# The gate's bias moves from a TensorE product to VectorE's read of the bank, and tanh from four calls to two

## The chip, the cores and the metric

The kernel runs on one core of one Trainium2 chip. The metric is the device time of one execution in microseconds (us); the figure for a kernel is the median of its timed runs. Before the change it is 1723.68 us (three runs, 1722.9 to 1724.15 us).

## The reference, cut to what matters

Sixteen batches of 512 tokens with 256 features go through one layer: masked attention with a gate, then a mixture of experts. Both have a residual. The change touches only the gate; the experts follow unchanged.

```python
xn = layernorm(x)
q, k, v = xn @ Wq.T, xn @ Wk.T, xn @ Wv.T              # 8 heads of 32
attn = softmax(where(adj != 0, q @ k.T / sqrt(32), -inf))
c = attn @ v                                            # 512 x 256 a batch
gate = sigmoid(concatenate([c, xn], axis=2) @ Wg.T + bg)    # bg: 256 values
x1 = x + gate * xn + (1 - gate) * c
x2 = x1 + experts(layernorm(x1))                        # top 2 of 8, and a shared one
```

The kernel writes the sigmoid with tanh: gate = (1 + tanh(s / 2)) / 2, where s is the sum with the bias. So x1 = x + c + (xn - c) * (1 + tanh(s / 2)) / 2.

## The kernel before, in words

**Work in slots.** The attention phase is written as periods b = -1 ... 17, one for each batch in the steady state, of 32 slots p = 0 ... 31. Every engine has a function `at(b, p)` that issues its part of slot p in a fixed order; there is no planner. Engines run ahead of or behind one another only as semaphores let them. In period b a slot works on one attention tile n of batch b (128 queries by 512 keys of one head) and on pieces of the batches b + 1 (normalising, transposing, Q and K) and b - 1 (gate, residual, second normalisation), which fill the slots by the table `UNIT_AT`.

**The tile's way through the engines.** In slot p TensorE multiplies the scores of tile p into one of two banks S (L532). VectorE scales and masks them, finds the row maximum and writes pf (L916, one custom instruction). ScalarE takes exp one slot later (L677). TensorE transposes the tile three slots after its scores (L543), into one of two banks T. The tile is copied to pt another slot later: by ScalarE (L665), or for the tiles 14 and 22 of a period by VectorE (L908). Every eight tiles TensorE multiplies pt by V (L576, a run of 32 products, in slots 4, 12, 20 and 28).

- TensorE's scores of tile n wait until VectorE has finished tile n - 2, since there are two banks S.
- TensorE's transposes of tile n wait for its exp, and until tile n - 2 has been copied out of its bank T.
- The run L576 in slot 20 waits for the copies up to tile 15, the run in slot 28 for those up to tile 23.

**The units beside the tiles.** The other products go through three rotating banks G: a unit waits until the third unit before it has been freed. `g_free` counts freed units in the order of the table, whichever engine frees them. Z0 to Z3 (slots 14 to 17) are the gate's four quarters of 128 tokens: 128 x 256 sums each. P0 and P1 (slots 18, 19) transpose the next batch's xn; ScalarE reads each in the slot after (L605), VectorE the remainder a slot later (L769). Q0 (22, 23) and K0 (24, 25) follow. X0 and X1 (29, 30) transpose the second normalisation xn2, which GpSimd writes (L1062) after VectorE's statistics, and VectorE copies them out (L785).

**A quarter Z, before.** TensorE opens the bank with a product of `pick2` (two rows of ones, the rest zero) and `bg2` (the bias as a high and a low part in two rows), line 486, and then adds twelve products: two halves of the features, three products for each operand's high and low parts, for xn and for c. ScalarE, one slot later, reads the bank and writes z = tanh(bank / 2) (L615); this frees the bank.

```python
pe.matmul(o[:, 0:D], pick2[:, :], bg2[:, :], start=True, stop=False)                       # 486
act.activation(z[:, k, :], o[:, 0:D], ACT.Tanh, scale=0.5).then_inc(g_free, 1)             # 615
```

**After the quarters.** VectorE works on halves (two quarters, 128 x 512): `gate` (L964, diff = (1 + z) * diff), `x1` (L969, x1 = diff / 2 + x1) and `stat2` (L804, statistics of x1), in slots 17, 18, 19 for the first half and 19, 20, 21 for the second, then `var2` in slot 23 (L810, L812). Within a slot VectorE issues: its copy of a tile to pt, the tile's L916, what it has to read of finished units, the normalising of c (slots 23 and 7), and last these steps.

**Start and end.** Before period 0 VectorE runs `prepare()`, which builds constants, among them `bgh` and `bg2`; the first tile stands behind it in VectorE's queue. The periods 16 and 17 have no attention tiles and run between the blocks of the experts (`seam`). The quarters run in the periods 1 to 16, 64 in all, of which the last four beside the experts.

Of the kernel before, what the change touches and what calls it, by code (L numbers as in the profile page):

```python
# [6 lines left out]
P = 128  # L7
F32 = mybir.dt.float32
F32R = mybir.dt.float32r
# [16 lines left out]
           "Z3": 17, "P0": 18, "P1": 19, "Q0": 22, "K0": 24, "X0": 29, "X1": 30}  # L26
HALVES = "QKV"

ACT_AT = {"exp": 5}
TURNED_BY_VECTOR = (14, 22)  # L30
DVE_AT = {"choose": 3, "mark": 4, "weigh": 6, "place": 14, "stat": 12, "var": 12, "bias0": 4, "bias1": 16, "gate": (17, 19),
          "x1": (18, 20), "stat2": (19, 21), "var2": 23}
POOL_AT = {"diff": 8, "x1": 10, "rstd": 12, "xn": 13, "rstd2": 24, "xn2": 25}
SCATTER_AT = {16 + j: j for j in range(8)}

# [37 lines left out]
def attention_phase(nc, sems, held, banks, x, adj, wqkv, wgate, bg, router_w, xn_dram, x1_dram, xt2_dram, xg_dram,  # L73
# [26 lines left out]
    if True:  # L100
# [45 lines left out]
        wg_h = sb("wg_h", [P, 2 * KF, D], F32R)  # L146
        wg_l = sb("wg_l", [P, 2 * KF, D], F32R)
        bgt = sb("bgt", [P, D])
        bgh = sb("bgh", [P, D], F32R)
        bg2 = sb("bg2", [P, D], F32R)  # L150
        pick2 = sb("pick2", [P, P], F32R)
        rw = sb("rw", [P, KF, E])
        rw_wide = sb("rw_wide", [P, KF, DK])
        lgt = sb("lgt", [P, P])
# [65 lines left out]
        s_lo = sem("s_lo")  # L220
        s_half = sem("s_half")
        s_pick = sem("s_pick")
        s_halves = sem("s_halves")
        s_gap = sem("s_gap")

# [204 lines left out]
        def tensor(pe):  # L430
# [13 lines left out]
            def do_unit(b, par, name, piece, end):  # L444
# [16 lines left out]
                if name[0] == "P":  # L461
                    pe.wait_ge(s_xn, B * NT + NT)
                    last = turn(o, xn, k)
                elif name[0] in "QK":
                    if first(b):
                        pe.wait_ge(s_lo, piece + 1)
                    if k == 0:
                        pe.wait_ge(g_free, unit(b, f"P{piece}") + 1)
                    xs = s if k == 0 else 1 - s
                    c0 = (D if name[0] == "K" else 0) + P * k  # L470
                    last = split(o[:, :], wqkv_h[:, piece, c0:c0 + P], wqkv_l[:, piece, c0:c0 + P],
                                 xt_h[xs][:, piece, :], xt_l[xs][:, piece, :], piece == 0, piece == KF - 1)
                elif name[0] == "V":
                    i = 2 * k + piece
                    for kf in range(KF):
                        last = split(o[:, D * piece:D * piece + D], xt_h[1 - s][:, kf, P * i:P * i + P],
                                     xt_l[1 - s][:, kf, P * i:P * i + P], wqkv_h[:, kf, 2 * D:],
                                     wqkv_l[:, kf, 2 * D:], kf == 0, kf == KF - 1)
                elif name[0] == "C":
                    pe.wait_ge(s_norm, A * 2 + 2)  # L480
                    last = turn(o, c_tok, k)
                elif name[0] == "Z":
                    if isinstance(b, int) and b == 1:
                        pe.wait_ge(s_set, 7)
                    tok = slice(P * k, P * k + P)
                    pe.matmul(o[:, 0:D], pick2[:, :], bg2[:, :], start=True, stop=False)
                    for kf in range(KF):
                        split(o[:, 0:D], xt_h[s][:, kf, tok], xt_l[s][:, kf, tok],
                              wg_h[:, KF + kf, :], wg_l[:, KF + kf, :], False, False)
                    for kf in range(KF):  # L490
                        pe.wait_ge(g_free, unit(b, f"C{kf}") + 1)
                        last = split(o[:, 0:D], ct_h[:, kf, tok], ct_l[:, kf, tok],
                                     wg_h[:, kf, :], wg_l[:, kf, :], False, kf == KF - 1)
                elif name[0] == "X":
                    pe.wait_ge(s_xn2, A * NT + NT)
                    last = turn(o, xn2, k)
# [94 lines left out]
        def scalar(act):  # L591
# [4 lines left out]
            def evacuate(b, par, name):  # L596
# [1 line left out]
                o = bank(b, name)  # L598
                k = int(name[1])
                act.wait_ge(g_full, unit(b, name) + 1)  # L600
                if name[0] in "ZLM":
                    act.wait_ge(g_free, unit(b, name))
                if name[0] == "P":

# [1 line left out]
                elif name[0] in "QK":  # L606
# [2 lines left out]
                        for h in range(GRP * k, GRP * k + GRP):  # L609
                            act.wait_ge(s_ref[h], (B - k) * 48)  # L610
                    act.activation(qk[:, k, QH if name[0] == "Q" else KH, :], o[:, :], ACT.Copy).then_inc(g_hi, 1)
                elif name[0] == "Z":

                    act.wait_ge(s_st, A * 32)
                    act.activation(z[:, k, :], o[:, 0:D], ACT.Tanh, scale=0.5).then_inc(g_free, 1)  # L615
                elif name[0] == "C":

                    act.activation(ct_h[:, k, :], o[:, :], ACT.Copy).then_inc(g_hi, 1)
# [8 lines left out]
            def pass_by(b, name):  # L627
# [5 lines left out]
                    act.wait_ge(g_free, unit(b, name))  # L633
                act.nop().then_inc(g_hi if name in HI else g_free, 1)

            def second_choice(A):

                act.wait_ge(s_rt, A * RT + RT_DL)
                act.activation(el[:, :], dl[:, :], ACT.Exp).then_inc(s_el, 1)

            def at(b, p):
# [6 lines left out]
                if first(b) and p == UNIT_AT["P1"] + 2:  # L648
                    act.activation(wg_h[:, :, :], x1[:, :, :], ACT.Copy).then_inc(s_set, 1)
                for name in ["L0"] if b > NB and p == 0 else [] if b > NB and p == 1 else done(b, p - 1):  # L650
                    if name[0] in "RVX":
                        pass
                    elif has(b, name, att, pre, post):
                        evacuate(b, par, name)
                    else:
                        pass_by(b, name)
                eb, ep, was = behind(b, p, EVAC, att)
                if was and ep not in TURNED_BY_VECTOR:

# [41 lines left out]
        def vector(dve):  # L701
            zf = z[:, :, :].rearrange("p i d -> p (i d)")
            df = diff[:, :, :].rearrange("p i d -> p (i d)")

            dve.memset(f32(pick2[:, :]), 0.0).then_inc(s_pick, 1)
            dve.wait_ge(s_pick, 1)
            dve.memset(f32(pick2[0:2, :]), 1.0).then_inc(s_set, 1)
            dve.memset(rw_wide[:, :, :], 0.0).then_inc(s_pick, 1)

            def split_qkv(k):  # L710

                dve.wait_ge(s_set, 2 + k)
                dve.tensor_tensor(wqkv_l[:, k, :], (df if k else zf)[:, 0:3 * D], f32(wqkv_h[:, k, :]),
                                  ALU.subtract).then_inc(s_lo, 1)

            def prepare():
# [6 lines left out]
                dve.wait_ge(s_rt0, 3)  # L723
                dve.tensor_scalar(start_e[:, :], iota_e[:, :], float(region), None, ALU.mult).then_inc(s_rt0, 1)

                dve.tensor_copy(bgh[:, :], bgt[:, :]).then_inc(s_set, 1)
                dve.wait_ge(s_pick, 2)
                dve.tensor_copy(rw_wide[:, :, 0:E], rw[:, :, :]).then_inc(s_pick, 1)
                dve.wait_ge(s_set, 5)
                dve.tensor_tensor(wg_l[:, :, :], x1[:, :, :], f32(wg_h[:, :, :]), ALU.subtract).then_inc(s_lo, 1)  # L730
                dve.tensor_tensor(bg2[:, :], bgt[:, :], f32(bgh[:, :]), ALU.subtract).then_inc(s_lo, 1)
                dve.wait_ge(s_lo, 4)
                dve.tensor_copy(bg2[0:1, :], bgh[0:1, :]).then_inc(s_lo, 1)
                dve.wait_ge(s_lo, 5)
                dve.wait_ge(s_rt0, 4)
                dve.wait_ge(s_pick, 3)
                dve.nop().then_inc(s_set, 2)

            def scores_mask(b, par, k):
# [18 lines left out]
            def low(b, par, name):  # L758
# [16 lines left out]
                elif name[0] == "V":  # L775

                    if not isinstance(b, int) or b >= 1:
                        dve.wait_ge(pv, b * 4)
                        dve.nop().then_inc(s_held_dve, 1)
                    dve.tensor_copy(v[:, 2 * k:2 * k + 2, :, :].rearrange("p i h d -> p (i h) d"),  # L780
                                    o[:, :].rearrange("p (j d) -> p j d", d=DK)).then_inc(g_free, 1)
                elif name[0] == "X":
                    dve.wait_ge(s_mix, A * 4 + 3)
                    dve.nop().then_inc(s_held_dve, 1)
# [109 lines left out]
            def at(b, p):  # L894
# [27 lines left out]
                    elif name[0] in "PQKC" or (name == "R0" and not late(b)):  # L922
                        skip(b, name)
                for name in done(b, p - 1):
                    if name[0] in "VX" and has(b, name, att, pre, post):
                        low(b, par, name)
                    elif name[0] in "VX":
# [30 lines left out]
                for half in range(2):  # L958
                    hs = slice(half * NT * D // 2, (half + 1) * NT * D // 2)
                    if post and p == DVE_AT["gate"][half]:  # L960

                        dve.wait_ge(g_free, unit(b, "Z3" if half else "Z1") + 1)
                        dve.wait_ge(s_d, A * 2 + 2)
                        dve.scalar_tensor_tensor(out=df[:, hs], in0=zf[:, hs], scalar=1.0, in1=df[:, hs],  # L964
                                                 op0=ALU.add, op1=ALU.mult).then_inc(s_mix, 1)
# [937 lines left out]
```

## Time and profile before

| what | value |
|---|---|
| median of three runs | 1723.68 us |
| the profiled execution's own time | 1724.81 us |
| its span, first to last instruction | 1723.1 us |
| TensorE matmul busy | 1679.2 us, 97% |
| VectorE busy | 1294.6 us, 75% |
| ScalarE busy | 1085.8 us, 63% |
| GpSimd busy | 666.9 us, 39% |
| instructions | 35527 |

The attention phase takes about the first 830 us and the experts the rest, with some of each beside the other at the seam. Busy time counts from the start of an instruction to its end; neighbours in the pipelines overlap by some tens of nanoseconds, so the step from one start to the next is shorter than a duration. An engine that is 97% busy can still be waiting in short gaps that lie inside these overlaps.

### The profile page before, as it was taken

The numbers are of one execution on the slowest core, as the hardware profiler recorded it, in microseconds if no ns is written. First come the engines' busy times: TensorE is split into PE (matmuls) and PEld (weight loads), VectorE is DVE, ScalarE is ACT, GpSimd is POOL, SyncE is SP. The second block draws the span as 40 slices with busy tenths as digits, with TensorE's granted clock in tenths as the row PEclk, the third lists the DMA queues.
The fourth block names the chain that finished last, engine by engine and source line by source line (L and its number), as shares of the span: only waits on it lengthen the run. The fifth ranks groups of instructions, "written<-read, shape, count | busy, mean of one in ns | idle before, by whom it ended". The sixth has DMA issues, their size and how long they took to land.

```text
span 1723.1 us, 35527 instructions
## 1 busy us (share of the span) xinstructions
PE 1679.2 (97%) x12185; PEld 1417.9 (82%) x12185; DVE 1294.6 (75%) x3220; ACT 1085.8 (63%) x2477; POOL 666.9 (39%) x512
## 2 busy tenths in 40 slices
PE   5999999999999999999999999999999999999997
PEld 4778888777887877887788888888898889888986
DVE  5688888888888888888555554777878787878784
ACT  4898888989888898988534333344444444434443
POOL 0146554456645445663331000034333443343334
PEclk9999999999999999999999999999999999999999
DMA  7355566656556665556333345587977786888773
GB/s 192 102 148 154 165 176 173 180 161 169 157 169 175 170 181 165 164 153 177 100 134 111 110 150 197 147 178 144 164 171 172 163 165 151 172 174 174 142 165 41
DMA packets 228081, 269.50 MB, mean 156 GB/s; under 512 B 107200, under 2 KB 184384, under 8 KB 222912
## 3 DMA queue, kind: packets, MB, share of 16 engines
q1 hardware_dynamic: 201312, 231.31, 50.2%
q0 software_dynamic: 26592, 35.93, 11.2%
q8 instruction: 99, 1.62, 0.4%
q14 instruction: 78, 0.64, 0.1%
HBM read 123.38 MB, written 74.86 MB: 115 GB/s over the span
## 4 chain that ended last, share of the span: by engine, by line
PE 45%; issue 1%; DVE 1%; DMA 1%; POOL 1%; ACT 1%; POOLq 0%; DVEq 0%; ACTq 0%
PE bank L1418 15%; PE bank L1420 15%; PE bank L1419 15%; DMA out_x<-yb,ix 1%; POOL out_x L1292 1%; DVE am L1587 0%; DVE wh L1547 0%; ACT ah L1513 0%; DVE xl L1578 0%; ACT yb L1501 0%; DVE al L1590 0%; ACT xh L1487 0%; PE bank L441 0%; DVE wa L1617 0%; PE bank L502 0%
## 5 line engine op out<-in xcount | busy, mean ns | idle before, releaser
L916 DVE CUSTOM_DVE_ANT_0 pf<-bank,bias_q 128x512 f32<-128x512 f32 x512 | 348.9, 687 | 130.2 <-PE bank L532 125.5
L1292 POOL DMA_INDIRECT out_x<-yb,ix x142 | 237.1, 1670 | 536.0 <-ACT yb L1501 409.9
L1513 ACT ACTIVATE ah<-am 128x512 fp32r<-128x512 f32 (+1 forms) x220 | 133.0, 605 | 424.7 <-DVE am L1587 424.7
L677 ACT ACTIVATE pf<-pf,nmax 128x512 f32<-128x512 f32 x512 | 373.7, 730 | 21.2 <-DVE nmax L916 21.2
L1418 PE MATMUL bank<-xh,wh 128*128 128x512 f32 (+1 forms) x880 | 334.4, 380 | 1.5 <-ACT pt L665 0.9
L1420 PE MATMUL bank<-xh,wl 128*128 128x512 f32 (+1 forms) x880 | 332.6, 378 | 0.0
L1419 PE MATMUL bank<-xl,wh 128*128 128x512 f32 (+1 forms) x880 | 332.5, 378 | 0.0
L543 PE MATMUL bank<-ident,pf 128*128 128x128 f32 x2048 | 312.6, 275 | 8.2 <-DVE pt L908 4.2
L543 PEld LDWEIGHTS bank<-ident,pf 128*128 128x128 f32 x2048 | 251.8, 141 | 64.6 <-issue 21.4
L665 ACT ACTIVATE pt<-bank 128x512 f32<-128x512 f32 x480 | 288.0, 600 | 10.3 <-PE bank L543 8.6
L1590 DVE TENSOR_TENSOR al<-am,ah 128x512 fp32r<-128x512 f32 (+1 forms) x220 | 146.7, 667 | 147.6 <-ACT ah L1513 147.6
L532 PE MATMUL bank<-stack 96*128 96x512 f32 x512 | 234.4, 458 | 5.8 <-DVE nmax L916 5.0
L1418 PE MATMUL bank<-wh,ah 128*128 128x256 f32 x824 | 232.6, 282 | 1.5 <-issue 1.5
L1420 PE MATMUL bank<-wh,al 128*128 128x256 f32 x824 | 232.6, 282 | 0.0
L1419 PE MATMUL bank<-wl,ah 128*128 128x256 f32 x824 | 232.6, 282 | 0.0
L1587 DVE TENSOR_TENSOR am<-sg,bank 128x512 f32<-128x512 f32 (+1 forms) x220 | 142.7, 649 | 81.6 <-PE bank L1420 78.0
L1418 PEld LDWEIGHTS bank<-xh,wh 128*128 128x128 f32 x880 | 165.5, 188 | 36.8 <-issue 3.8
L1420 PEld LDWEIGHTS bank<-xh,wl 128*128 128x128 f32 x880 | 165.3, 188 | 32.4
L1419 PEld LDWEIGHTS bank<-xl,wh 128*128 128x128 f32 x880 | 165.4, 188 | 29.8
L1017 POOL DMA_INDIRECT xg_dram<-xs,idx x128 | 132.9, 1038 | 107.8 <-DVE idx L892 60.9
L1511 ACT ACTIVATE sg<-bank 128x512 f32<-128x512 f32 (+1 forms) x220 | 124.2, 565 | 77.3 <-PE bank L1420 75.7
L1418 PEld LDWEIGHTS bank<-wh,ah 128*128 128x128 f32 x824 | 157.0, 190 | 3.6 <-issue 1.6
(209 smaller groups left out, 3050.6 us busy)
## 6 DMA issues: line engine op xcount, KB each, us to landing
raw<-in_w_all SPq DMA_DIRECT2D x39, 1536.0 KB, 7.5
stack<-qk SPq DMA_DIRECT2D x384, 128.0 KB, 2.4
adj_i<-in_adj SPq DMA_DIRECT2D x32, 512.0 KB, 4.7
xn<-in_x SPq DMA_DIRECT2D x16, 512.0 KB, 6.2
xn_dram<-xn SPq DMA_DIRECT2D x16, 512.0 KB, 2.9
xp<-in_x SPq DMA_DIRECT2D x16, 512.0 KB, 7.0
xnp<-xn_dram SPq DMA_DIRECT2D x16, 512.0 KB, 7.9
x_dram<-x SPq DMA_DIRECT2D x16, 512.0 KB, 3.2
```

What stands on the lines that cost most here:

```text
L532: pe.matmul(S[p % 2][:, :], stack[0:SR, hd, 0, P * tq:P * tq + P], stack[0:SR, hd, 1, :], start=True, stop=True).then_inc(s_full, 1)
L543: last = pe.transpose(T[ep % 2][:, P * kt:P * kt + P], pf[ep % RING][:, P * kt:P * kt + P], ident[:, :])
L665: act.activation(pt[r][:, j, :, P * (tq % 2):P * (tq % 2) + P], T[ep % 2][:, :].rearrange("p (k q) -> p k q", q=P), ACT.Copy).then_inc(t_f ...
L677: act.activation(pf[i][:, :], pf[i][:, :], ACT.Exp, bias=nmax[:, i:i + 1], scale=-1.0, accum_out=den[:, g, tq, j:j + 1]).then_inc(p_exp, 1)
L916: dve.tensor_tensor_reduce(pf[r][:, :], S[p % 2][:, :], bias_q[1 - par][:, tq, :], -SCALE, -3.0 * MASKED, ALU.add, ALU.min, nmax[:, r:r + ...
L1292: pool.indirect_dma_start(out=out, out_offset=bass.IndirectOffsetOnAxis(ap=ix[n % RING][:, i:i + 1], axis=0), in_=yb[s][:, i, :], in_offse ...
L1418: pe.matmul(out_, lh, rh, start=first, stop=False)
L1419: pe.matmul(out_, lh, rl, start=False, stop=False)
L1420: return pe.matmul(out_, ll, rh, start=False, stop=last)
L1513: act.activation(ah[s][:, m, 0:cols], am[m % 2][:, 0:cols], ACT.Copy).then_inc(s_ah, 1)
L1587: dve.tensor_tensor(am[m % 2][:, 0:cols], sg[m % 2][:, 0:cols], UB[m % 2][:, 0:cols], ALU.mult).then_inc(s_am, 1)
L1590: dve.tensor_tensor(al[s][:, m, 0:cols], am[m % 2][:, 0:cols], f32(ah[s][:, m, 0:cols]), ALU.subtract).then_inc(s_al, 1)
```

## The change: what it does

TensorE's product of `pick2` and `bg2` goes, and with it the constants that it needed. VectorE reads each quarter out of its bank in the slot after the product, adds the bias (which lies in `bgt` as a row repeated on all 128 partitions) and writes z; this frees the bank. ScalarE takes tanh in place over two quarters (128 x 512) at a time, in slots 17 and 19, after it has read the units of that slot and before its copy to pt. VectorE's steps gate, x1 and stat2 each move one slot later. The gate waits for the tanh through a new semaphore.

```diff
-ACT_AT = {"exp": 5}
+ACT_AT = {"exp": 5, "tanh": (17, 19)}
-DVE_AT = {..., "gate": (17, 19), "x1": (18, 20), "stat2": (19, 21), "var2": 23}
+DVE_AT = {..., "gate": (18, 20), "x1": (19, 21), "stat2": (20, 22), "var2": 23}
...
 # TensorE, a unit Z
-                    pe.matmul(o[:, 0:D], pick2[:, :], bg2[:, :], start=True, stop=False)
...
-                              wg_h[:, KF + kf, :], wg_l[:, KF + kf, :], False, False)
+                              wg_h[:, KF + kf, :], wg_l[:, KF + kf, :], kf == 0, False)
...
 # ScalarE
-                elif name[0] == "Z":
-
-                    act.wait_ge(s_st, A * 32)
-                    act.activation(z[:, k, :], o[:, 0:D], ACT.Tanh, scale=0.5).then_inc(g_free, 1)
...
+            def gates(b, half):
+
+                hs = slice(half * NT * D // 2, (half + 1) * NT * D // 2)
+                act.wait_ge(g_free, unit(b, "Z3" if half else "Z1") + 1)
+                act.activation(zf[:, hs], zf[:, hs], ACT.Tanh, scale=0.5).then_inc(s_tanh, 1)
...
+                if post and p in ACT_AT["tanh"]:
+                    gates(b, ACT_AT["tanh"].index(p))
...
 # VectorE, constants
-            dve.memset(f32(pick2[:, :]), 0.0).then_inc(s_pick, 1)
-            dve.wait_ge(s_pick, 1)
-            dve.memset(f32(pick2[0:2, :]), 1.0).then_inc(s_set, 1)
...
-                dve.tensor_copy(bgh[:, :], bgt[:, :]).then_inc(s_set, 1)
...
-                dve.tensor_tensor(bg2[:, :], bgt[:, :], f32(bgh[:, :]), ALU.subtract).then_inc(s_lo, 1)
-                dve.wait_ge(s_lo, 4)
-                dve.tensor_copy(bg2[0:1, :], bgh[0:1, :]).then_inc(s_lo, 1)
...
 # VectorE, reading units
+                elif name[0] == "Z":
+                    dve.wait_ge(s_st, A * 32)
+                    dve.nop().then_inc(s_held_dve, 1)
+                    dve.tensor_tensor(z[:, k, :], o[:, 0:D], bgt[:, :], ALU.add).then_inc(g_free, 1)
...
-                        dve.wait_ge(g_free, unit(b, "Z3" if half else "Z1") + 1)
+                        dve.wait_ge(s_tanh, A * 2 + half + 1)
```

## Rows read from the trace of the kernel before

**Rows 1.** A stretch: length, busy us of PE, PEld, DVE, ACT, POOL; clock, DMA, GB/s.
```profile
468.00:515.00 47.00, 46.80 (x427) 38.34 (x427) 38.46 (x124) 41.82 (x105) 24.00 (x21) 1.00 0.63 180
```
**Rows 2.** Waits from 92 to 840 us: engine, line, released by, total us, times, longest.
```profile
DVE pf L916 <- PE bank L532: 107.0, 153, 2.1
...
PE bank L543 <- DVE pt L908: 4.0, 15, 0.7
```
**Rows 3.** Line 486 over the whole span, then TensorE's timeline (start, us) around one quarter.
```profile
L486 PE MATMUL bank<-bg,pick x64: 281/364/384, 92.8 to 865.0; 128*128 128x256 f32 x64
...
397.49 0.36 PE L486 MATMUL bank<-bg,pick 128*128 128x256 f32 x1
397.69 0.28 PE L435 MATMUL bank<-wg_h,xt_h 128*128 128x256 f32 x1
397.81 0.28 PE L436 MATMUL bank<-wg_l,xt_h 128*128 128x256 f32 x1
```
**Rows 4.** VectorE's timeline, slots 18 to 26 of one period: start, us, instruction, [idle before].
```profile
454.57 0.69 DVE L916 CUSTOM_DVE_ANT_0 pf<-bank,bias_q 128x512 f32<-128x512 f32 x1 [0.31 <-PE bank L532]
...
455.19 0.69 DVE L969 SCALAR_TENSOR_TENSOR x<-diff,x 128x512 f32<-128x512 f32 x1
455.79 0.68 DVE L916 CUSTOM_DVE_ANT_0 pf<-bank,bias_q 128x512 f32<-128x512 f32 x1
...
458.87 0.73 DVE L969 SCALAR_TENSOR_TENSOR x<-diff,x 128x512 f32<-128x512 f32 x1
459.63 0.69 DVE L916 CUSTOM_DVE_ANT_0 pf<-bank,bias_q 128x512 f32<-128x512 f32 x1
...
466.09 0.68 DVE L908 COPY pt<-bank 128x512 f32<-128x512 f32 x1
```
**Rows 5.** TensorE's timeline, slots 18 to 28 of the same period.
```profile
453.96 0.40 PE L532 MATMUL bank<-stack 96*128 96x512 f32 x1
...
454.63 0.60 PE L441 MATMUL bank<-ident,xn 128*128 128x128 f32 x4
454.98 0.48 PE L532 MATMUL bank<-stack 96*128 96x512 f32 x1
455.30 0.60 PE L543 MATMUL bank<-ident,pf 128*128 128x128 f32 x4
...
456.50 0.63 PE L543 MATMUL bank<-ident,pf 128*128 128x128 f32 x4
...
458.92 0.50 PE L532 MATMUL bank<-stack 96*128 96x512 f32 x1
...
466.92 0.63 PE L543 MATMUL bank<-ident,pf 128*128 128x128 f32 x4 [0.22 <-DVE pt L908]
467.43 0.51 PE L532 MATMUL bank<-stack 96*128 96x512 f32 x1
467.87 0.63 PE L543 MATMUL bank<-ident,pf 128*128 128x128 f32 x4
```
**Rows 6.** ScalarE's timeline, slots 19 and 20 of the same period.
```profile
455.26 0.60 ACT L605 ACTIVATE xt_h<-bank 128x512 fp32r<-128x512 f32 x1
455.76 0.59 ACT L665 ACTIVATE pt<-bank 128x512 f32<-128x512 f32 x1
456.24 0.72 ACT L677 ACTIVATE pf<-pf,nmax 128x512 f32<-128x512 f32 x1
456.85 0.20 ACT L677 ACTIVATION_READ_ACCUMULATOR pf<-pf,nmax 128x1 f32 x1
```
**Rows 7.** VectorE's timeline before the first tile.
```profile
27.45 0.42 DVE L731 TENSOR_TENSOR bg<-bgt,bgh 128x256 fp32r<-128x256 f32 x1
...
28.55 0.69 DVE L916 CUSTOM_DVE_ANT_0 pf<-bank,bias_q 128x512 f32<-128x512 f32 x1 [0.36 <-DVE bg L733]
```
**Rows 8.** GpSimd's timeline, then TensorE's X0, slots 25 to 29 of the same period.
```profile
465.58 4.84 POOL L1062 TENSOR_SCALAR xn<-x,mv,rstd 128x256 f32<-128x256 f32 x4 [0.24 <-POOL rstd L1054]
...
471.07 0.60 PE L441 MATMUL bank<-ident,xn 128*128 128x128 f32 x4
```

More of the change, by code:

```diff
@@ L27 @@
 HALVES = "QKV"
-ACT_AT = {"exp": 5}
+ACT_AT = {"exp": 5, "tanh": (17, 19)}
 TURNED_BY_VECTOR = (14, 22)
-DVE_AT = {"choose": 3, "mark": 4, "weigh": 6, "place": 14, "stat": 12, "var": 12, "bias0": 4, "bias1": 16, "gate": (17, 19),
-          "x1": (18, 20), "stat2": (19, 21), "var2": 23}
+DVE_AT = {"choose": 3, "mark": 4, "weigh": 6, "place": 14, "stat": 12, "var": 12, "bias0": 4, "bias1": 16, "gate": (18, 20),
+          "x1": (19, 21), "stat2": (20, 22), "var2": 23}
 POOL_AT = {"diff": 8, "x1": 10, "rstd": 12, "xn": 13, "rstd2": 24, "xn2": 25}
@@ L148, in attention_phase @@
         bgt = sb("bgt", [P, D])
-        bgh = sb("bgh", [P, D], F32R)
-        bg2 = sb("bg2", [P, D], F32R)
-        pick2 = sb("pick2", [P, P], F32R)
         rw = sb("rw", [P, KF, E])
@@ L222, in attention_phase @@
         s_pick = sem("s_pick")
+        s_tanh = sem("s_tanh")
         s_halves = sem("s_halves")
@@ L483, in do_unit @@
                     if isinstance(b, int) and b == 1:
-                        pe.wait_ge(s_set, 7)
+                        pe.wait_ge(s_set, 5)
                     tok = slice(P * k, P * k + P)
-                    pe.matmul(o[:, 0:D], pick2[:, :], bg2[:, :], start=True, stop=False)
                     for kf in range(KF):
                         split(o[:, 0:D], xt_h[s][:, kf, tok], xt_l[s][:, kf, tok],
-                              wg_h[:, KF + kf, :], wg_l[:, KF + kf, :], False, False)
+                              wg_h[:, KF + kf, :], wg_l[:, KF + kf, :], kf == 0, False)
                     for kf in range(KF):
@@ L600, in evacuate @@
                 act.wait_ge(g_full, unit(b, name) + 1)
-                if name[0] in "ZLM":
+                if name[0] in "LM":
                     act.wait_ge(g_free, unit(b, name))
@@ L650, in at @@
                 for name in ["L0"] if b > NB and p == 0 else [] if b > NB and p == 1 else done(b, p - 1):
-                    if name[0] in "RVX":
+                    if name[0] in "RVXZ":
                         pass
@@ L703, in vector @@
             df = diff[:, :, :].rearrange("p i d -> p (i d)")
-            dve.memset(f32(pick2[:, :]), 0.0).then_inc(s_pick, 1)
-            dve.wait_ge(s_pick, 1)
-            dve.memset(f32(pick2[0:2, :]), 1.0).then_inc(s_set, 1)
             dve.memset(rw_wide[:, :, :], 0.0).then_inc(s_pick, 1)
             def split_qkv(k):
-                dve.wait_ge(s_set, 2 + k)
+                dve.wait_ge(s_set, 1 + k)
                 dve.tensor_tensor(wqkv_l[:, k, :], (df if k else zf)[:, 0:3 * D], f32(wqkv_h[:, k, :]),
@@ L724, in prepare @@
                 dve.tensor_scalar(start_e[:, :], iota_e[:, :], float(region), None, ALU.mult).then_inc(s_rt0, 1)
-                dve.tensor_copy(bgh[:, :], bgt[:, :]).then_inc(s_set, 1)
-                dve.wait_ge(s_pick, 2)
-                dve.tensor_copy(rw_wide[:, :, 0:E], rw[:, :, :]).then_inc(s_pick, 1)
-                dve.wait_ge(s_set, 5)
-                dve.tensor_tensor(wg_l[:, :, :], x1[:, :, :], f32(wg_h[:, :, :]), ALU.subtract).then_inc(s_lo, 1)
-                dve.tensor_tensor(bg2[:, :], bgt[:, :], f32(bgh[:, :]), ALU.subtract).then_inc(s_lo, 1)
-                dve.wait_ge(s_lo, 4)
-                dve.tensor_copy(bg2[0:1, :], bgh[0:1, :]).then_inc(s_lo, 1)
-                dve.wait_ge(s_lo, 5)
-                dve.wait_ge(s_rt0, 4)
-                dve.wait_ge(s_pick, 3)
+                dve.wait_ge(s_pick, 1)
+                dve.tensor_copy(rw_wide[:, :, 0:E], rw[:, :, :]).then_inc(s_pick, 1)
+                dve.wait_ge(s_set, 3)
+                dve.tensor_tensor(wg_l[:, :, :], x1[:, :, :], f32(wg_h[:, :, :]), ALU.subtract).then_inc(s_lo, 1)
+                dve.wait_ge(s_lo, 3)
+                dve.wait_ge(s_rt0, 4)
+                dve.wait_ge(s_pick, 2)
                 dve.nop().then_inc(s_set, 2)
@@ L924, in at @@
                 for name in done(b, p - 1):
-                    if name[0] in "VX" and has(b, name, att, pre, post):
+                    if name[0] in "VXZ" and has(b, name, att, pre, post):
                         low(b, par, name)
-                    elif name[0] in "VX":
+                    elif name[0] in "VXZ":
                         skip(b, name)
```

## The prediction

> **What bounds the kernel now.** I read the busy time by stretch first. In a stretch of the attention phase TensorE is busy for 46.80 of 47 us, ScalarE for 41.82 and VectorE for 38.46, at a granted clock of 1.00 [rows 1]. That makes TensorE the bound on average, but its records overlap, so short waits hide in that figure. The table of waits says where: VectorE waits for TensorE's scores 153 times for 107.0 us, and TensorE waits for VectorE's copy of a tile to pt 15 times for 4.0 us, once in each of the 15 periods with quarters and tiles [rows 2]. So within a period the lead changes hands. I then laid the three timelines of one period side by side. In the quarters' slots 14 to 17 TensorE leads: in slot 18 VectorE still idles 0.31 us until the scores issued at 453.96 let it start at 454.57 [rows 4, 5]. From there no idle time stands before VectorE until its copy at 466.09, and TensorE's transposes at 466.92 wait 0.22 us for that copy [rows 4, 5]. The reader should see two handovers in between. TensorE's transposes in slot 20 start at 456.50, 0.74 us after ScalarE's copy to pt began at 455.76 [rows 5, 6]; ScalarE was there no earlier because it had first to read P0, which TensorE had only begun at 454.63. And the tile step of slot 21 at 459.63 comes 0.71 us after its scores at 458.92, while the step before it on VectorE, 458.87 to 459.63, is 0.76 us for an instruction that elsewhere takes 0.60 (455.19 to 455.79): here VectorE was ready some 0.16 us before TensorE [rows 4, 5].
>
> **The change, part by part.**
>
> *TensorE.* One product of 256 columns goes from each quarter. The first product behind a group of transposes takes 0.20 us to the next start, the ones after it 0.12 (397.49, 397.69, 397.81) [rows 3]. Another product becomes the first one, so 0.12 us is saved, not the 364 ns of the record, which overlaps its neighbours. That is 0.48 us a period and 7.7 us for all 64.
>
> *Constants.* Between 27.45 and 28.55 us VectorE builds bg2 while the first tile stands behind it; 0.36 us of this is the wait behind whatever comes last, so 0.74 us goes [rows 7]. All later work hangs on that tile, so I count it whole; the bounds are 0 and 0.74.
>
> *VectorE's four additions.* The trace has no addition of 128 x 256 from a bank. The nearest row is the subtraction of that shape at 0.42 us [rows 7], less the 0.09 by which neighbours overlap (0.69 us long, 0.60 from start to start [rows 4]): 0.33 us. Bounds are 0 and the 0.60 of the double width. They wait for a quarter that TensorE finished before the scores of VectorE's current tile, so the wait is over when VectorE arrives. Those in slots 15 to 17 fall into idle time like the 0.31 us before slot 18, and in slot 17 the gate's 0.60 leaves. Without that cover they would cost up to 3 x 0.33 us a period. The bank of a quarter comes free in the slot after it, as before; Q0, the third unit after Z3, needs its bank four slots after Z3's addition.
>
> *VectorE's steps, one slot later.* In slots 18 to 20 one addition and one gate come in and one x1 (458.87) goes behind slot 21's tile step. Gate and x1 count 0.60 each, so 0.33 us is added up to there, on a start that is 0.48 us earlier. VectorE would be at slot 21 0.15 us earlier than now; TensorE decides that step, as it does now. Behind slot 21's tile step the moved x1 adds 0.60 us, and nothing leaves before the copy of tile 22 in slot 26 (stat2 only goes from slot 21 to 22). Either bound of the addition's cost leaves this sum as it is: at 0.60 VectorE comes 0.12 us later than now, within its lead of 0.16.
>
> *ScalarE's tanh in place.* Each tanh of a half must be at least as long as a copy of that size, 0.48 us from start to start, and at most the exp's 0.61 us up to its accumulator's read (456.24 to 456.85) [rows 6]. I take 0.55, between the two, as nothing in the trace decides. The first, in slot 17, stands where ScalarE waited for a quarter before, and costs nothing. The second, in slot 19, stands between P0's read and the copy of tile 15, and it waits for Z3's addition, which ends at about 454.57 - 0.48 + 0.62 + 0.42 = 455.13. P0's read starts 0.48 earlier, at 454.78, and takes 0.50 (455.26 to 455.76), so tanh starts at 455.28 without waiting, and the copy at 455.83 in place of 455.76. Queued behind it are that copy and an exp; behind the copy stands TensorE, whose transposes come at 456.57 in place of 456.50. So the 0.48 us that the quarters saved is gone in slot 20, and 0.07 more.
>
> The Trainium skill ("ScalarE: Activation LUTs", section "What ACT_TABLE_LOAD costs") gives an activation with immediate scale and bias 186 ns and 0.833 ns an element, and an overlap of 93 ns: an estimate of 0.52 us for this one. No row has the operation; by that figure the sum below would be 0.4 us smaller.
>
> *The sum.* The tile step of slot 21 comes 0.07 later and the copy of tile 22 comes 0.07 + 0.60 = 0.67 us later, and with it the transposes at 466.92. Something returns at once: the next transposes started 0.44 us behind their scores (467.43, 467.87) where an unhindered pair takes 0.32 (454.98, 455.30) [rows 5], so 0.12 us of waiting for ScalarE is swallowed. That leaves 0.55 us a period, with bounds of 0.48 and 0.73 (tanh at either end; the 0.12 not returned). GpSimd's xn2 ends at 465.58 + 4.84 = 470.42 and X0 starts at 471.07 [rows 8]; the statistics ahead of it come 0.67 later and X0 itself 0.55, so 0.53 of the 0.65 us between them remains. The periods 1 to 15 add 15 x 0.55 = 8.25 us. The last four quarters stand between expert blocks with no tiles: 0.48 us saved. With the start, 8.25 - 0.74 - 0.48 = +7.0 us. The profiled execution's 1724.81 becomes 1731.8; on the median of the runs, which is 1.1 us lower, 1730.7 us. By its bounds alone (0.48 without any help, 0.73 with neither start nor end) the case spans 1729.7 to 1734.6 us; I allow it 1727.5 to 1735.
>
> **The rivals.** A difference of 0.2%, 3.4 us, is about what a measurement of this kernel can tell from no change.
>
> *Faster: TensorE's saving goes through.* For it: TensorE is the busiest engine, and VectorE has 107.0 us of waiting for scores [rows 2]. Against it: that room is not where the work goes; the copy of tile 22 is already late in every period. It decides at that copy: it must start no later than 466.09 - 0.48 in this period's time, which needs some 1.1 us less work on VectorE behind slot 18 than I count. The time would be 1723.68 - 7.7 - 0.74 = 1715.2 us. The Trainium skill ("Perfetto Trace Analysis", section "Identifying Performance Opportunities") says to relieve the most contended engine, which would mean this; the same page adds that the engine can change from regime to regime, which is what the timeline shows. Chance 0.14.
>
> *The same: the tanh does not hold slot 20.* If ScalarE gets through slot 19 in time (P0 read sooner, or the wait for tile 15's copy softer than I read it), the run in slot 20 comes 0.48 earlier and VectorE decides slot 21, at 459.63 - 0.16 + 0.33 - 0.48 = 459.32, 0.31 earlier; the copy of tile 22 is then 0.60 - 0.31 = 0.29 late, and 0.17 us a period remains: 15 x 0.17 - 1.2 = +1.3, 1725.0 us. Chance 0.14.
>
> *Slower still: GpSimd becomes the bound.* If the statistics slip so far that the 0.65 us before X0 is used up, TensorE waits there too. At 0.3 us a period beyond the forecast that is 15 x 0.3 = 4.5 us, 1735.2 us. It decides from 0.53 us of further delay of var2. Against it: no row has TensorE waiting for xn2 now. Chance 0.10.
>
> **How the numbers follow.** The forecast has the remaining 0.62. The predicted time is its 1730.7 us. Faster is 0.14, the same 0.14, slower 0.62 + 0.10 = 0.72. The range reaches from 1720.5, the lower edge of the same, to 1736, above the third rival; it leaves out the fast case and a little above.
>
> **What would show it.** Right: in slot 20 TensorE's transposes wait about half a microsecond for ScalarE's copy; in slot 27 L543 still waits for L908, longer than 0.22 us; a period from Z0 to Z0 is about 0.55 us longer; the first tile comes 0.7 us earlier. Wrong: no wait of TensorE in slot 20 (then the second rival), L908 off the list of waits (the first), TensorE waiting for L1062 (the third). An addition well above 0.60 us, or a table load before each tanh, would make it wrong beyond all of these.

## The result, and the profile after

The changed kernel takes 1734.24 us (median of five runs, 1733.29 to 1735.27) against 1724.15 us (1722.9 to 1725.63) for the kernel before on the same chip: a ratio of 1.006, 95% interval 1.0049 to 1.0071, +10.1 us. The forecast was 1730.7 us, +7.0. The profiled execution took 1735.27 us, the longest of the five, with a span of 1733.5.

The page of the changed kernel: TensorE 5.6 us less busy, VectorE 18.7 us more, and the share of TensorE is 97% as before.

```profile
span 1733.5 us, 35490 instructions
...
PE 1673.6 (97%) x12121; PEld 1411.7 (81%) x12121; DVE 1313.3 (76%) x3279; ACT 1085.2 (63%) x2445; POOL 661.7 (38%) x512
```

The same stretch of the same period as in [rows 1] (2 us later; columns as there), then the waits from 92 to 840 us as in [rows 2].

```profile
470.00:517.00 47.00, 46.36 (x423) 37.84 (x424) 39.20 (x126) 41.49 (x101) 24.17 (x20) 1.00 0.63 177
```

```profile
DVE pf L914 <- PE bank L529: 96.6, 161, 2.7
...
PE bank L540 <- DVE pt L906: 10.8, 16, 0.7
...
PE bank L540 <- ACT pt L666: 7.6, 16, 1.1
```

The wait for ScalarE's copy was there before, but small:

```profile
PE bank L543 <- ACT pt L665: 0.4, 2, 0.2
```

TensorE's transposes (L540, before L543) now wait for VectorE's copy to pt 10.8 us in place of 4.0, and for ScalarE's copy 7.6 us in place of 0.4. That is 14.0 us more; TensorE's shorter quarters give back some 0.4 us a period, 15 x 0.4 = 6 us. The remaining 8.0 us is about what 15 periods became longer (15 x 0.56 = 8.4).

TensorE's timeline of the period of [rows 5]. It begins with Z0 at 448.04; before, Z0 began at 445.71, and the next one at 495.90. All positions below count from there.

```profile
448.04 0.36 PE L433 MATMUL bank<-wg_h,xt_h 128*128 128x256 f32 x1
...
456.57 0.60 PE L439 MATMUL bank<-ident,xn 128*128 128x128 f32 x4
...
458.95 0.63 PE L540 MATMUL bank<-ident,pf 128*128 128x128 f32 x4 [0.44 <-ACT pt L666]
...
461.37 0.50 PE L529 MATMUL bank<-stack 96*128 96x512 f32 x1
...
469.92 0.63 PE L540 MATMUL bank<-ident,pf 128*128 128x128 f32 x4 [0.73 <-DVE pt L906]
470.44 0.50 PE L529 MATMUL bank<-stack 96*128 96x512 f32 x1
470.78 0.60 PE L540 MATMUL bank<-ident,pf 128*128 128x128 f32 x4
...
498.77 0.36 PE L433 MATMUL bank<-wg_h,xt_h 128*128 128x256 f32 x1
```

ScalarE in slots 19 and 20, as [rows 6], with the second tanh (L633) between P0's read and the copy:

```profile
457.20 0.60 ACT L602 ACTIVATE xt_h<-bank 128x512 fp32r<-128x512 f32 x1 [1.24 <-PE bank L439]
457.70 0.62 ACT L633 ACTIVATE z<-z 128x512 f32<-128x512 f32 x1
458.22 0.59 ACT L666 ACTIVATE pt<-bank 128x512 f32<-128x512 f32 x1
```

VectorE, as [rows 4]: the addition of Z3 (L779), the tile step of slot 21, the moved x1 behind it, and the copy of tile 22.

```profile
456.51 0.69 DVE L914 CUSTOM_DVE_ANT_0 pf<-bank,bias_q 128x512 f32<-128x512 f32 x1 [0.46 <-PE bank L529]
...
457.13 0.42 DVE L779 TENSOR_TENSOR z<-bank,bgt 128x256 f32<-128x256 f32 x1
457.46 0.68 DVE L962 SCALAR_TENSOR_TENSOR diff<-z,diff 128x512 f32<-128x512 f32 x1
...
462.09 0.69 DVE L914 CUSTOM_DVE_ANT_0 pf<-bank,bias_q 128x512 f32<-128x512 f32 x1 [0.27 <-PE bank L529]
...
463.31 0.68 DVE L967 SCALAR_TENSOR_TENSOR x<-diff,x 128x512 f32<-128x512 f32 x1
...
469.10 0.68 DVE L906 COPY pt<-bank 128x512 f32<-128x512 f32 x1
```

What the reader sees, each as its distance from Z0, before and after: P0's transposes 8.92 and 8.53 us (the quarters saved 0.39), slot 20's transposes 10.79 and 10.91 (the saving is gone, and 0.12), the tile step of slot 21 13.92 and 14.05, the copy of tile 22 20.38 and 21.06 (+0.68), the transposes behind it 21.21 and 21.88 (+0.67), the next ones 22.16 and 22.74 (+0.58), the next Z0 50.19 and 50.73 (+0.54).

The start and GpSimd's xn2, as [rows 7] and [rows 8]:

```profile
27.53 1.22 DVE L727 TENSOR_TENSOR wg_l<-x,wg_h 128x1024 fp32r<-128x1024 f32 x1
29.11 0.69 DVE L914 CUSTOM_DVE_ANT_0 pf<-bank,bias_q 128x512 f32<-128x512 f32 x1 [0.36 <-DVE wg_l L727]
```

TensorE's wait for this first tile, before and after:

```profile
29.39 0.47 PE L532 MATMUL bank<-stack 96*128 96x512 f32 x1 [3.94 <-DVE nmax L916]
```

```profile
29.96 1.43 PE L529 MATMUL bank<-stack 96*128 96x512 f32 x2 [3.04 <-DVE nmax L914]
```

```profile
468.62 4.83 POOL L1060 TENSOR_SCALAR xn<-x,mv,rstd 128x256 f32<-128x256 f32 x4 [0.24 <-POOL rstd L1052]
```

Last, TensorE at the seam, in period 16: Z3 and X0, in the kernel before and then in the changed one.

```profile
864.96 0.38 PE L486 MATMUL bank<-bg,pick 128*128 128x256 f32 x1 [0.18 <-ACT z L615]
...
888.71 0.60 PE L441 MATMUL bank<-ident,xn 128*128 128x128 f32 x4
```

```profile
874.30 0.39 PE L433 MATMUL bank<-wg_h,xt_h 128*128 128x256 f32 x1 [1.09 <-DVE z L779]
...
898.77 0.63 PE L439 MATMUL bank<-ident,xn 128*128 128x128 f32 x4 [0.63 <-POOL xn L1060]
```

Z3 waited 0.18 us for Z1's bank when ScalarE emptied it; now it waits 1.09 us, because VectorE empties the bank only behind an expert step. X0's wait of 0.63 us for xn2 is new.

The table breaks the profiled spans at common points: Z0 of periods 1 and 15, VectorE's first expert step (am), and X0 of period 16. The experiments e1 to e10 are explained in the next section. All values in us.

| kernel | Z0 of period 1 | mean of the 14 periods up to Z0 of 15 | Z0 of 15 to am | am to X0 | span |
|---|---|---|---|---|---|
| before | 92.81 | 50.37 | 36.01 | 54.67 | 1723.1 |
| after | 91.63 | 50.94 | 38.05 | 55.98 | 1733.5 |
| e1, product out | 91.99 | 50.04 | 36.23 | 54.33 | 1717.5 |
| e2, steps later | 92.59 | 50.79 | 36.24 | 55.45 | 1729.9 |
| e3, steps back | 91.30 | 50.59 | 36.14 | 55.95 | 1726.4 |
| e5, tanh behind | 91.05 | 50.62 | 35.86 | 55.92 | 1726.1 |
| e4, both | 90.47 | 50.13 | 35.87 | 55.93 | 1718.7 |
| e7, Z3 twice | 90.73 | 51.19 | 37.15 | 57.11 | 1736.2 |
| e8, Z0 twice | 89.99 | 50.95 | 37.06 | 55.97 | 1731.0 |
| e9, last period | 91.36 | 50.95 | 36.67 | 55.94 | 1731.9 |
| e4 again | 91.18 | 50.25 | 35.30 | 55.96 | 1720.4 |
| e6, seam | 91.06 | 50.06 | 36.66 | 53.75 | 1717.2 |
| e10, seam, var2 | 90.88 | 50.12 | 36.36 | 53.76 | 1717.4 |

From before to after: -1.18 to the first Z0, 14 x 0.56 = +7.9, +2.04 in period 15, +1.31 at the seam, +0.34 behind X0; together +10.4.

### The profile page after: what moved, and what is told of

It is laid out like the page before. It is cut to its first block and busy times, and to the rows that moved or that the text cites. A ratio compares the mean times of both kernels' runs of the same rounds, so it can differ in the third digit from the quotient of the medians.

```text
span 1733.5 us, 35490 instructions
## 1 busy us (share of the span) xinstructions
PE 1673.6 (97%) x12121; PEld 1411.7 (81%) x12121; DVE 1313.3 (76%) x3279; ACT 1085.2 (63%) x2445; POOL 661.7 (38%) x512
## 5 line engine op out<-in xcount | busy, mean ns | idle before, releaser
L540 PE MATMUL bank<-ident,pf 128*128 128x128 f32 x2048 | 311.6, 274 | 21.2 <-DVE pt L906 11.0
L540 PEld LDWEIGHTS bank<-ident,pf 128*128 128x128 f32 x2048 | 252.8, 141 | 74.7 <-issue 34.2
L666 ACT ACTIVATE pt<-bank 128x512 f32<-128x512 f32 x480 | 286.2, 596 | 11.5 <-PE bank L540 10.1
L1015 POOL DMA_INDIRECT xg_dram<-xs,idx x128 | 126.8, 991 | 113.8 <-DVE idx L890 60.0
```

The source lines that it names most:

```text
L540: last = pe.transpose(T[ep % 2][:, P * kt:P * kt + P], pf[ep % RING][:, P * kt:P * kt + P], ident[:, :])
L666: act.activation(pt[r][:, j, :, P * (tq % 2):P * (tq % 2) + P], T[ep % 2][:, :].rearrange("p (k q) -> p k q", q=P), ACT.Copy).then_inc(t_f ...
```

## The experiments

Each was timed in five rounds beside the kernel before on its chip (medians 1724.25 us for e2 to e5, 1724.58 for e1 and e7 to e9, 1723.76 for the last three). "On before" is the difference to that median.

**Two edits, one at a time.** The forecast rests on two costs: the steps that stand a slot later on VectorE, and tanh in front of the copy on ScalarE. *e2_steps_later* is the kernel before with the steps moved; *e3_steps_back* is the changed kernel with the steps where they were; *e5_tanh_behind* is the changed kernel with tanh behind the copy; *e4_both* has the edits of e3 and e5.

```diff
 # e2 (before); e3 and e4 make the reverse edit in the changed kernel
-DVE_AT = {..., "gate": (17, 19), "x1": (18, 20), "stat2": (19, 21), "var2": 23}
+DVE_AT = {..., "gate": (18, 20), "x1": (19, 21), "stat2": (20, 22), "var2": 23}
 # e5 and e4, ScalarE
-                if post and p in ACT_AT["tanh"]:
-                    gates(b, ACT_AT["tanh"].index(p))
                 eb, ep, was = behind(b, p, EVAC, att)
                 if was and ep not in TURNED_BY_VECTOR:
...
                                    ACT.Copy).then_inc(t_free, 1)
+                if post and p in ACT_AT["tanh"]:
+                    gates(b, ACT_AT["tanh"].index(p))
```

Expected of e2: 

> The kernel before with one edit: gate, x1 and stat2 each a slot later, as the change has them; the bias stays on TensorE, tanh stays a call for each quarter. First theory (the order of VectorE's steps decides: the x1 that moves behind slot 21's tile step makes the copy of tile 22 0.60 us late): a period is 0.48 us longer, about 15 x 0.48 = +7.2 us over before, and TensorE's wait for L908 in slot 27 grows from 0.22 to about 0.8 us. Rival (the four additions are the cost, as work that VectorE has no room for): no additions here, so within 1 us of before.

Expected of e3: 

> The changed kernel with gate, x1 and stat2 back in the slots of before (17 to 21); the additions on VectorE and the tanh of two quarters in slots 17 and 19, ahead of the copy to pt, stay. First theory: what TensorE saves in the quarters (0.48 us a period) is still lost in slot 20 to the tanh, but nothing is behind slot 21's tile step any more, so a period is as before within 0.1 us; with the earlier start about -1 us against before, between -3 and +2. Rival (the additions are the cost): all four are still there, so about as slow as the changed kernel, +10 us.

Expected of e5: 

> The changed kernel with the tanh of two quarters moved behind ScalarE's copy to pt in the same slot; gate, x1 and stat2 stay a slot later. First theory: TensorE no longer waits in slot 20 (0.44 us in the changed kernel), the tile step of slot 21 comes about 0.3 us earlier, and what remains is the moved x1: about 0.17 us a period, +1.3 us against before, between 0 and +4. Rival (the additions are the cost): +10 us as the changed kernel. A third theory (the tanh in slot 19 alone is the cost): as fast as the next run, some 6 us below before.

Expected of e4: 

> The changed kernel with both: gate, x1 and stat2 in the slots of before, and the tanh behind the copy to pt. First theory: TensorE's saving reaches slot 21 except for the 0.33 us of Z3's addition that VectorE has left over: 0.31 us a period earlier, 15 x 0.31 + 0.74 + 0.48 = about -5.9 us against before, between -8 and -3. Rival (the additions are the cost): all four are still there, so no faster than before, up to +10 us.

Measured: e2 1731.24 us (+7.0 on before, ratio 1.0036, 1.0023 to 1.005); e3 1728.57 (+4.3, 1.0029, 1.002 to 1.0039); e5 1728.02 (+3.8, 1.0024, 1.0014 to 1.0033); e4 1721.64 (-2.6, 0.9985, 0.9976 to 0.9994). The waits from 92 to 840 us, of e2, e3, e5 and e4 in this order:

```profile
PE bank L543 <- DVE pt L908: 10.4, 15, 0.7
...
PE bank L543 <- ACT pt L665: 0.2, 1, 0.2
```

```profile
PE bank L540 <- ACT pt L666: 7.7, 16, 1.1
PE bank L540 <- DVE pt L906: 4.3, 16, 1.0
```

```profile
PE bank L540 <- DVE pt L906: 10.6, 15, 0.7
...
PE bank L540 <- ACT pt L664: 0.2, 1, 0.2
```

```profile
PE bank L540 <- DVE pt L906: 6.9, 15, 1.0
...
PE bank L540 <- ACT pt L664: 0.4, 2, 0.2
```

The table of waits separates the causes: VectorE's copy is waited for 10.4 to 10.8 us in the three kernels whose steps stand later and 4.0 to 6.9 in the kernel before, e3 and e4, ScalarE's copy 7.6 or 7.7 us in the two with tanh in front of it and at most 0.4 in the others. Both costs are real and nearly add up: against e4's period, tanh in front costs 0.46 us, the steps 0.49, both 0.81. e2 came out as expected; e4 has the expected sign, but its gain falls short of its range (-8 to -3); e3 missed: with the steps back a period is still 0.22 us longer than before, and am to X0 1.3 us longer, which my expectation did not have. e5 stands at the edge of its range for the second reason.

**TensorE's saving alone.** *e1_product_out* leaves the bias out of the computation and is otherwise the kernel before.

```diff
-                    pe.matmul(o[:, 0:D], pick2[:, :], bg2[:, :], start=True, stop=False)
...
-                              wg_h[:, KF + kf, :], wg_l[:, KF + kf, :], False, False)
+                              wg_h[:, KF + kf, :], wg_l[:, KF + kf, :], kf == 0, False)
```

> The kernel before without TensorE's bias product in the 64 quarters; the bias is left out of the computation, everything else stays (the constants are built as before, ScalarE reads the banks as before). It measures what the freed 0.12 us a quarter is worth by itself. The theory behind the forecast: the handovers in slots 20 and 27 are late because of what comes in on ScalarE and VectorE, not because TensorE's saving could not be used. Then nearly the whole saving comes through: 0.40 to 0.48 us a period, 15 x 0.45 + 0.4 behind the attention phase = -7 us (-8 to -5), and the copy of tile 22 starts about 0.45 us earlier against Z0. Rival: VectorE's chain sets the period and TensorE's saving turns into waiting: 0 to -1 us.

Measured: 1718.4 us (-6.2 on before, 0.9964, 0.9951 to 0.9977). The copy of tile 22 and the transposes behind it, on VectorE and then TensorE, in a period whose Z0 began at 442.68:

```profile
462.65 0.68 DVE L907 COPY pt<-bank 128x512 f32<-128x512 f32 x1
```

```profile
463.48 0.63 PE L542 MATMUL bank<-ident,pf 128*128 128x128 f32 x4 [0.22 <-DVE pt L907]
```

They come 19.97 and 20.80 us behind Z0, both 0.41 earlier than before, and the wait is still the 0.22 of [rows 5]: everything up to there shifts as one. The freed product is worth its time when nothing comes in elsewhere. The rival, that VectorE's chain sets the period by itself, is out. e1 also shows that the additions aren't wholly free in e4's order: e4 and its repetition (e4_again, below) gain 3.6 and 4.6 us less, 1.6 of it at the seam. How much of the rest is the additions and how much the tanh behind the copy was not separated.

**Which additions are covered.** *e7_z3_twice* and *e8_z0_twice* issue one addition of the changed kernel a second time, into a tile that nobody reads.

```diff
+                    if k == 3:                                   # e8: k == 0
+                        dve.tensor_tensor(spare[:, :], o[:, 0:D], bgt[:, :], ALU.add)
                     dve.tensor_tensor(z[:, k, :], o[:, 0:D], bgt[:, :], ALU.add).then_inc(g_free, 1)
```

Expected of e7: 

> The changed kernel with the addition of quarter Z3 (slot 18) issued twice, the first time into a spare tile: one more step of 0.33 us in 16 places. The forecast's view: the second tanh waits for this addition and the copy to pt behind it; in the changed kernel's trace the addition ends 0.15 us before tanh starts, so 0.18 us of the 0.33 reach ScalarE and TensorE's transposes, and VectorE itself has 0.27 us of idle before slot 21. So 0.18 to 0.33 us a period, +2.7 to +5 us on the changed kernel (15.0 us above the kernel before at most, 12.7 at least). Rival: slots 15 to 18 are covered by VectorE's waits for scores, all four additions alike: 0 on the changed kernel.

Expected of e8: 

> The changed kernel with the addition of quarter Z0 (slot 15) issued twice, the first time into a spare tile. VectorE idles 0.75 us behind it in the changed kernel's trace, so the forecast's view is that 0.33 us more is covered: 0 on the changed kernel (-0.5 to +0.7 us). Rival: VectorE has no cover in the quarters' slots and every addition costs its step: +0.33 x 15 = +5 us.

Measured: e7 1739.51 us (+14.9 on before, 1.0087, 1.0074 to 1.01), e8 1733.86 us (+9.3, 1.0055, 1.0042 to 1.0068), the changed kernel in its own comparison +10.1. So the second addition in slot 15 costs nothing that can be measured, and the one in slot 18 about 5 us. The idle time of VectorE's tile step in slot 16 was 0.75 us in the changed kernel and is 0.41 in e8:

```profile
452.31 0.69 DVE L914 CUSTOM_DVE_ANT_0 pf<-bank,bias_q 128x512 f32<-128x512 f32 x1 [0.75 <-PE bank L529]
```

```profile
450.77 0.69 DVE L917 CUSTOM_DVE_ANT_0 pf<-bank,bias_q 128x512 f32<-128x512 f32 x1 [0.41 <-PE bank L530]
```

In e7 the addition, tanh and the transposes follow one another, on VectorE, ScalarE and TensorE:

```profile
458.72 0.42 DVE L782 TENSOR_TENSOR z<-bank,bgt 128x256 f32<-128x256 f32 x1
```

```profile
459.17 0.63 ACT L634 ACTIVATE z<-z 128x512 f32<-128x512 f32 x1
```

```profile
460.44 0.63 PE L541 MATMUL bank<-ident,pf 128*128 128x128 f32 x4 [0.65 <-ACT pt L667]
```

Tanh starts 0.03 us behind the end of the addition, and TensorE's wait in slot 20 grows from 0.44 to 0.65 us; the mean period grows by 0.25. Of 0.33 us, 0.25 comes through, some 3.8 us in 15 periods; another 1.1 us falls at the seam (57.11 against 55.98 us).

**Period 15.** The stretch from Z0 of period 15 to am was 2.04 us longer in the profile of the changed kernel, but not in e3 or e5. *e9_last_period* puts tanh behind the copy in this period only.

```diff
+                last = isinstance(b, int) and b == NB - 1
-                if post and p in ACT_AT["tanh"]:
+                if post and p in ACT_AT["tanh"] and not last:
                     gates(b, ACT_AT["tanh"].index(p))
...
                                    ACT.Copy).then_inc(t_free, 1)
+                if post and p in ACT_AT["tanh"] and last:
+                    gates(b, ACT_AT["tanh"].index(p))
```

> The changed kernel with tanh behind the copy to pt in period 15 alone, the last period with tiles, which beside its own work splits weights for the experts. The stretch from its Z0 to the experts' first step on VectorE is 38.05 us in the changed kernel and 36.01 in the kernel before. Theory: the extra 2.0 us needs both edits together there (tanh in front of the copy keeps TensorE's transposes back, VectorE idles for them and is the bound afterwards); with tanh out of the way the stretch goes to 36.0 to 36.4 us, -1.7 to -2.0 us on the changed kernel (some 8.2 us above the kernel before). Rival: the extra comes from the steps that stand a slot later beside the splits, wherever tanh is: the stretch stays at 37.7 us or more, -0.3 us.

Measured: 1734.28 us (+9.7 on before, 1.0057, 1.0045 to 1.007), no difference from the changed kernel that can be measured. Neither number was met: the stretch is 36.67 us. Read in two parts, it shows why.

The first part runs to TensorE's scores of slot 26, at a granted clock of 1.00 in all kernels. It takes 19.44 us before, 20.88 in the changed kernel and 20.46 to 20.94 in e3, e7 and e8, whose tanh also stands in front of the copy in this period; in e9 it is 19.63, and in all nine profiles without that tanh 19.09 to 19.88. Period 15 has no P0 and P1, so ScalarE and TensorE come to slot 20 early, and tanh is held by Z3's addition. Tanh, and the transposes of slot 20 behind it, in the changed kernel, then the same transposes in e9, which don't wait:

```profile
815.28 0.63 ACT L633 ACTIVATE z<-z 128x512 f32<-128x512 f32 x1 [1.96 <-DVE z L779]
```

```profile
816.54 0.63 PE L540 MATMUL bank<-ident,pf 128*128 128x128 f32 x4 [1.07 <-ACT pt L666]
```

```profile
814.88 0.60 PE L540 MATMUL bank<-ident,pf 128*128 128x128 f32 x4
```

The second part, up to am, takes 15.68 us in e3 and e4_again, where the granted clock stays at 1.00, and 16.21 to 17.17 in the other eleven profiles, where its mean is 0.89 or 0.90. e4 shows that no edit is needed for this: its two profiles, of one kernel, have 16.24 and 15.68. In the changed kernel TensorE waited 0.92 and 1.16 us for VectorE, and from 828.2 to 831.5 us the granted clock was 0.50, the lower of its two levels (1.2 GHz). TensorE's run of 32 products in slot 28 fell into that time and took 2.84 us; in e4_again it took 1.93. The two runs as windows, columns as in [rows 1]:

```profile
829.61:832.45 2.84, 2.84 (x34) 1.31 (x33) 0.80 (x4) 2.00 (x5) 2.77 (x3) 0.67 0.03 6
```

```profile
817.54:819.47 1.93, 1.93 (x34) 1.00 (x33) 1.50 (x5) 1.41 (x4) 1.93 (x2) 1.00 0.03 8
```

So the change costs some 1.3 us in the first part (20.88 and e8's 20.62 against 19.44), 1.07 of it TensorE's wait for ScalarE, and e9 takes that out. My theory that both edits are needed falls, since e3 shows the same wait with the steps back, and so does its rival, since e2 with the later steps has 19.31. The second part goes with the clock: e9's is 17.04, e3's 15.68, and that alone makes e3's whole stretch look as short as before.

**The seam.** Every kernel with the additions on VectorE has am to X0 at 55.9 to 56.0 us (e7, with one more, 57.1); without them, and the steps in place, it is 54.3 to 54.7. e2 has no additions and shows 55.45, with X0 waiting 0.64 us for xn2: the later steps bring that wait by themselves. *e6_seam* is e4 with the order of VectorE's reads changed in period 16 alone; *e10_seam_both* also moves var2 there; *e4_again* is their base.

```diff
-                for name in done(b, p - 1):
+                names = done(b, p - 1)
+                if isinstance(b, int) and b == NB and p in (15, 16, 17, 18):
+                    names = {15: ["Z0", "Z1"], 16: [], 17: ["Z2", "Z3"], 18: []}[p]
+                for name in names:
...
 # e10 as well
-                if post and p == DVE_AT["var2"]:
+                if post and p == (21 if isinstance(b, int) and b == NB else DVE_AT["var2"]):
```

Expected of e4_again: 

> The kernel e4_both once more, as the base of the next two on one chip. Expected as before: -2 to -3 us against the kernel before.

Expected of e6: 

> The kernel e4_both, and in period 16 alone VectorE reads Z1 right behind Z0 (slot 15) and Z3 right behind Z2 (slot 17), ahead of its expert step, so that the bank which TensorE's Z3 needs is free early. Theory: the 1.09 us that TensorE waits there for Z1's addition is time on the path; the wait goes, the stretch from the experts' first step to Z3 falls from 31.48 to about 30.4 us, and all behind it comes 1.1 us earlier: -1.1 us (-1.4 to -0.7) against e4_both. Rival: xn2 doesn't come earlier, and X0's wait for it grows by what Z3 gains: 0.

Expected of e10: 

> The kernel e6_seam, and in period 16 var2 stands in slot 21 in place of 23, one expert step earlier on VectorE, so that GpSimd starts xn2 some 4 us earlier. Theory: X0's wait of 0.64 us for xn2 goes as well: -0.6 us against e6_seam, -1.7 us (-2.1 to -1.2) against e4_both. Rival: the 0.64 us comes back at the next wait behind X0: 0 against e6_seam.

Measured: e4_again 1722.12 us (-1.6 on before, 0.9989, 0.998 to 0.9998, short of the expected -2 to -3), e6 1718.85 (-4.9, 0.9968, 0.9956 to 0.9981), e10 1719.52 (-4.2, 0.9974, 0.9963 to 0.9985). X0 in e4_again, then xn2 and X0 in e6:

```profile
885.89 0.63 PE L439 MATMUL bank<-ident,xn 128*128 128x128 f32 x4 [0.64 <-POOL xn L1060]
```

```profile
876.80 4.86 POOL L1063 TENSOR_SCALAR xn<-x,mv,rstd 128x256 f32<-128x256 f32 x4 [0.24 <-POOL rstd L1055]
```

```profile
882.24 0.60 PE L439 MATMUL bank<-ident,xn 128*128 128x128 f32 x4
```

Z3's and X0's waits are gone, and am to X0 falls by 2.2 us, to 53.75: reading the quarters ahead of the expert step was worth twice the 1.1 us that I expected. Against am, xn2 starts 1.7 us earlier (48.31 in place of 49.98 us) and takes 4.86 in place of 5.83 us, so X0 no longer meets it. That left e10 nothing to gain (53.76; its rival had the number, but the wait was already gone and did not come back elsewhere). Of the 3.3 us between e6 and its base, outside the expected range, 2.2 are at the seam. The other 1.1 us is not explained: in the profiles it is what is left of 2.7 us less in 14 periods, which the edit does not touch, against 1.4 us more in period 15 and 0.4 behind X0, and e4's two profiles differ by 14 x 0.12 = 1.7 us in the 14 periods alone. e6 is faster than the kernel before and the changed one.

## Why the prediction was right in kind and small by 3 us

- **TensorE's 0.48 us a period**: 0.39 in the changed kernel and 0.40 in e1. Z0 gives only 0.05 of its 0.12 us (448.04 to 449.60 against 445.71 to 447.32 before).
- **Tanh holds slot 20**: right. Its step is 0.52 us (457.70 to 458.22); I had taken 0.55. From the figures of the Trainium skill ("ScalarE: Activation LUTs", section "What ACT_TABLE_LOAD costs") the estimate was 0.52, and the trace agrees. TensorE waits 0.44 us there, as foretold, and its transposes come 0.12 later in place of 0.07, the shortfall of the quarters less the 0.03 of tanh.
- **The addition**: 0.33 us a step and 0.42 long, as assumed; covered in slot 15 (e8), and in slot 18 only nearly, with 0.15 us to spare before tanh in the changed kernel (e7).
- **The moved x1**: right. The copy of tile 22 is 0.68 late (forecast 0.67), 0.09 is given back (0.12), the mean period grows by 0.56 (0.55). That the copy comes out so close is in part luck: from the tile step of slot 21 to the copy x1 adds 0.55 in place of 0.60 (6.46 us before, 7.01 after), which makes up for the 0.05 more in slot 20. e2 alone shows this step, +0.42 a period.
- **xn2 in a period with tiles**: 0.49 us remains between its end (473.45) and X0 (473.94); 0.53 was forecast. No wait there.
- **The start**: -0.74 forecast, 0.91 measured. From TensorE's first scores to VectorE's first tile it takes 3.73 us in the kernel before, e1 and e2, and 2.82 or 2.83 in the ten kernels with the new start. The forecast had left out the copy that builds bgh (0.20 us from start to start). The sign that the forecast named, a first tile 0.7 us earlier, can't be read from one profile: the first scores themselves start at 24.5 to 26.3 us, and in the profile shown the tile came later (29.11 against 28.55). Nor can the first Z0: it also depends on where the clock was low. From 50 to 55 us the granted clock was 0.66 before and 1.00 after.
- **The steps that failed in size**: "The last four quarters stand between expert blocks with no tiles: 0.48 us saved" is +1.31 us, 1.8 off. I had looked at TensorE's queue alone; the additions moved the freeing of the bank to VectorE, where an expert step stands in front, and the xn2 wait of the third rival appeared here, once. e6 removes both waits at once and gains 2.2 us there; e2 shows the xn2 wait from the later steps alone. And period 15 was counted as one of 15 with 0.55. Without P0 in front, tanh there waits for Z3's addition, and TensorE for 1.07 us in place of 0.44; the period costs some 1.3 us up to slot 26, and most of the rest of the 2.04 in the profile lies behind slot 26, where the clock was low for a time in both kernels. Together that is 1.8 and some 0.7 of the 3.1 us between forecast and result; the rest is within what profiles of one kernel differ.

Of the rivals, "the tanh does not hold slot 20" met its condition in e5: 0.25 us a period there against the 0.17 worked out. "TensorE's saving goes through" is what e1 shows without the other parts. The Trainium skill ("Perfetto Trace Analysis", section "Identifying Performance Opportunities") would relieve the most contended engine: e1 agrees with it by 6.2 us, and the whole change, which relieves the same engine, is 10.1 us slower, since the work went into the two places where that engine already waited or nearly did.

## What to carry to other kernels

Where the lead passes from engine to engine within a period, work moved off the busiest engine is priced by the place it lands in: the same addition was free in slot 15 and cost 0.25 us a period three slots later. Put new work of an in-order queue behind whatever another engine waits for, not in front: two such reorderings turned +10.1 us into -2.6 (-1.6 when repeated), and a third, at the seam, into -4.9. A stretch where two phases interleave needs its own look, because the engine that frees a buffer there may have another phase's work in front of it.

## What had not been expected of the hardware

GpSimd's xn2, the same four instructions, took 4.83 to 4.85 us in the periods 1 to 14 of every kernel, but in period 16 5.83 in e4_again and 6.40 in e10. VectorE's busy share does not explain it: it was 0.87 beside the short ones in the changed kernel's periods 2 to 14, 0.54 and 0.70 beside these two. What did it was not separated, so the cause stays open. The clock was not the same in all executions: beside the last tiles it stayed at 1.00 in two of thirteen profiles and fell to 0.5 for a time in the others, and with it goes up to 1.5 us there (15.68 against 17.17). And one kernel's profiles differ by more than the smallest edits here are worth: e4's two spans are 1718.7 and 1720.4 us.
